# A three-stage routed kernel: one of three threshold comparisons on ScalarE, experts' lists in pairs, a constant loaded by DMA, filler matmuls on TensorE

**Profiler page.** The page is one execution under the profiler, slowest core; times in us unless marked ns, Lnnn a source line. Parts: engine busy times, 40 slices in busy tenths (PEclk is TensorE's granted clock), DMA queues, the critical chain, the costliest instruction groups (busy, mean ns, idle before and its releaser), DMA issues. The chain is left out here.

```text
span 964.9 us, 15090 instructions
## 1 busy us (share of the span) xinstructions
PE 788.9 (82%) x4624; PEld 461.8 (48%) x4624; DVE 588.1 (61%) x1326; ACT 457.7 (47%) x758; POOL 517.8 (54%) x440
## 2 busy tenths in 40 slices
PE   4579999999999999999999999831147999999760
PEld 1134455455455455455455445521146687777550
DVE  4257778788788788788788785338775223332120
ACT  3546766765765765765765764300002423333330
POOL 2545746746746746746745753011007646888875
PEclk7699999999999999999999999755556778889895
DMA  1000030010010010010010000010001223434432
GB/s 51 8 12 13 1 104 22 16 39 23 15 37 22 15 37 22 15 37 22 15 37 24 26 27 15 26 34 0 0 1 44 38 45 57 68 67 70 67 31 27
DMA packets 48267, 29.58 MB, mean 31 GB/s; under 512 B 10332, under 2 KB 43868, under 8 KB 48220
## 3 DMA queue, kind: packets, MB, share of 16 engines
q1 hardware_dynamic: 36956, 20.32, 7.7%
q0 software_dynamic: 11264, 8.66, 6.7%
HBM read 14.93 MB, written 13.83 MB: 30 GB/s over the span
## 5 line engine op out<-in xcount | busy, mean ns | idle before, releaser
L755 DVE TENSOR_REDUCE nmax<-scores 128x2 f32<-128x1024 f32 x128 | 151.4, 1218 | 18.8 <-PE scores L1025 17.4
L667 ACT ACTIVATE pT<-scores 128x1024 f32<-128x1024 f32 x128 | 129.8, 1038 | 62.8 <-PE scores L1042 61.7
L574 POOL TENSOR_TENSOR p_sum<-p_sum,pT 128x1024 f32<-128x1024 f32 x64 | 150.9, 2357 | 6.5 <-POOL p_sum L574 5.7
L1532 POOL DMA_INDIRECT out<-y,idx x64 | 101.8, 1591 | 45.1 <-DVE y L1611 20.8
L1524 POOL DMA_INDIRECT g_sb<-table_scratch,idx x64 | 65.3, 1020 | 92.3 <-issue 89.2
L582 POOL TENSOR_SCALAR rstd<-var 128x4 f32<-128x4 f32 x32 | 6.2, 193 | 192.8 <-DVE var L812 192.8
L565 POOL TENSOR_TENSOR p_sum<-pT 128x1024 f32<-128x1024 f32 x32 | 75.4, 2358 | 56.6 <-ACT pT L667 54.6
L1579 ACT ACTIVATE hT<-scores,b 128x512 f32<-128x512 f32 x64 | 42.8, 688 | 75.6 <-PE scores L1657 75.5
L1667 PE MATMUL tmisc<-w,hT 128*128 128x128 f32 x512 | 69.8, 303 | 2.3 <-ACT hT L1579 2.3
L1667 PEld LDWEIGHTS tmisc<-w,hT 128*128 128x128 f32 x512 | 69.1, 221 | 3.1 <-ACT hT L1579 2.6
L817 DVE TENSOR_SCALAR row<-h,mv,rstd 128x128 f32<-128x128 f32 x64 | 51.2, 859 | 26.0 <-POOL rstd L585 18.6
(11 more groups left out here) (180 smaller groups left out, 1577.3 us busy)
## 6 DMA issues: line engine op xcount, KB each, us to landing
table_scratch<-row SPq DMA_DIRECT2D x16, 272.0 KB, 2.4
xT<-in_x SPq DMA_DIRECT2D x16, 256.0 KB, 2.7
out<-h SPq DMA_DIRECT2D x16, 256.0 KB, 2.7
w<-in_w SPq DMA_DIRECT2D x16, 256.0 KB, 3.2
g_sb<-table_scratch,idx POOLq DMA_INDIRECT x64, 2.5
out<-y,idx POOLq DMA_INDIRECT x64, 3.3
logits_scratch<-lgT SPq DMA_DIRECT2D x15, 64.0 KB, 2.0
b<-in_b SPq DMA_DIRECT2D x8, 64.0 KB, 3.6
```

The lines of the kernel that those rows point to most:

```text
L574: nc.gpsimd.tensor_tensor(p_sum[:, 2 * p:2 * p + 2, :], p_sum[:, 2 * p:2 * p + 2, :], pT[:, kc, 2 * p:2 * p + 2, :], ALU.add).then_inc(sum ...
L667: nc.scalar.activation(pT[:, kc, 2 * p:2 * p + 2, :], s_ps[BANKS["P2", k][0] - 4][:, :, :], ACT.Exp, scale=SC_T).then_inc(p_ok, 1)
L755: nc.vector.tensor_reduce(nmax[:, at:at + 2], s_ps[BANKS["P1", k][0] - 4][:, :, :], AX.X, ALU.max, negate=True).then_inc(max_ok, 1)
L1532: nc.gpsimd.indirect_dma_start(out=out_rows, out_offset=bass.IndirectOffsetOnAxis(ap=idx[:, n // NT, n % NT, j:j + 1], axis=0), in_=y[n % ...
```

**Old kernel.**

| what | value |
|---|---|
| median of 3 runs | 963.8 us (961.59 to 964.9) |
| the profiled execution: its own time | 966.91 us |
| its span | 964.9 us |
| busy share of the span: PE, DVE, ACT, POOL | 82%, 61%, 47%, 54% |
| 656 to 707 us (search): PE busy, DVE busy, granted clock | 8.83 us, 40.26 us, 0.50 |
| 747 to 800 us: PE busy, POOL busy, granted clock | 50.24 us, 25.86 us, 0.74 |
| 875 to 965 us: PE busy, POOL busy, granted clock | 49.69 us, 64.97 us, 0.81 |
| one comparison with its count, 128x512 (DVE), mean | 743 ns, the next one starts 0.67 us after it |
| the Exp pass with its sum, 128x512 (ACT), mean | 722 ns and 186 ns for the sum's read |
| first gather issued, first scatter issued | 726.11 us, 750.1 us |

**Task.**

```python
x_flat = x.reshape(N, Dd)                      # layer norm of h, N = 8192, Dd = 128
logits = x_flat @ Wr                           # 8 experts
probs = jax.nn.softmax(logits, axis=0)         # over the tokens
vals, idx = jax.lax.top_k(probs.T, C)          # C = 1024 tokens for each expert
selected = x_flat[idx]
h = jax.nn.gelu(jnp.einsum('ecd,edf->ecf', selected, W1) + b1[:, None, :], approximate=False)
out_e = jnp.einsum('ecf,efd->ecd', h, W2) + b2[:, None, :]
weighted = vals[..., None] * out_e
output = jnp.zeros_like(x_flat).at[idx.reshape(-1)].add(weighted.reshape(-1, Dd))
```

**Modification.**

- The search runs on floats in place of bit patterns. The upper 16 bits of each probability, as a number, are searched in 7 steps, then a key made of both halves in 8 steps. In each step VectorE makes two of the three counts, and ScalarE the third, by Sign with the candidate as bias and a sum of the signs; the bounds that the sums are compared with follow from that (`PASS_AT`). Two small VectorE operations per step make the candidates where there were three.
- The tile of constants `iota` (128 x 64 x 64 bf16) is loaded by DMA during stage one; before, 64 GpSimd memsets wrote it at the start of the search.
- The lists are made in the groups (0), (1, 2), (3, 4), (5, 6), (7), two experts in one set of 64 matmuls with twice the columns on both sides.
- TensorE runs filler matmuls (128x256 fp32, `keep_warm`) whose results nothing reads: 4 at the start of stage two, 3 in each search step, 10 more up to the first list.
- Stage three is reordered: for each n, `hidden(n)`, `turn(n + 1)`, `output(n)`; lists after tiles 1, 3 and 6; VectorE's `result(n)` follows `copy_gT(n + 1)`.

```diff
@@ -40,8 +40,12 @@
 NF = F // P
 ROWS = P // NC
 TW = DM + E
-SEARCH_BITS = 30
+HIGH_BITS = 14
+SEARCH_STEP = [float(4 ** (HIGH_BITS // 2 - 1 - i)) for i in range(HIGH_BITS // 2)] \
+    + [float(4 ** (7 - i)) / 65536 for i in range(8)]
+SEARCH_UNIT = [1.0] * (HIGH_BITS // 2) + [1.0 / 65536] * 8
 LO, HI = 16, CAP // 16
+PASS_AT = [float(B * L - CAP)] * 2 + [float(B * L - 2 * CAP)]
 EPS = 1e-5
 SC_T = float(D) ** -0.5
 
@@ -130,9 +134,12 @@
     c["tok_col"] = np.tile(col.astype(np.float32).reshape(1, -1), (P, 1))
     c["tok_row"] = p.astype(np.float32)[:, None]
 
-    steps = np.array([[k << (SEARCH_BITS - 2 * i - 2) for k in (1, 2, 3)]
-                      for i in range(SEARCH_BITS // 2)], np.int32)
-    c["two_bits"] = np.tile(steps.reshape(1, -1), (P, 1))
+    c["search"] = np.tile(np.concatenate(
+        [(np.arange(1, 4) - 0.5 * SEARCH_UNIT[i] / SEARCH_STEP[i]) * SEARCH_STEP[i]
+         for i in range(len(SEARCH_STEP))] + [PASS_AT]).astype(np.float32)[None, :], (P, 1))
+    bits = (np.arange(HI, dtype=np.float32).view(np.uint32) >> 16).astype(np.uint32)
+    c["iota"] = np.repeat(bits * 65536 + bits, NC * B // 2).astype(np.uint32)\
+        .view(np.int32).reshape(1, -1)
     return c
 
...
                 for dst, n in ((group, "group"), (before, "before"), (expert, "expert"),
-                               (two_bits, "two_bits"), (tok_col, "tok_col"),
+                               (search, "search"), (tok_col, "tok_col"),
                                (tok_row, "tok_row")):
                     with nc.allow_non_contiguous_dma(reason="one column, once"):
                         sp.dma_start(dst[:, :], A[n]).then_inc(sel_in, 16)
+                sp.dma_start(iota[:, :, :].rearrange("p n c -> p (n c)").bitcast(I32),
+                             A["iota"].to_broadcast([P, HI * NC * B // 2])).then_inc(sel_in, 16)
...
-        hot_hi = [sb(f"hot_hi{s}", [P, HI, CB], BF16) for s in range(2)]
-        hot_lo = [sb(f"hot_lo{s}", [P, LO, CB], BF16) for s in range(2)]
-        hot_tok = [sb(f"hot_tok{s}", [P, 2, LO, CB], BF16) for s in range(2)]
-        idx_low = sb("idx_low", [HI, LO])
-        iota = sb("iota", [P, HI, CB], BF16)
+        hot_hi = [sb(f"hot_hi{s}", [P, 2, HI, CB], BF16) for s in range(2)]
+        hot_lo = [sb(f"hot_lo{s}", [P, 2, LO, CB], BF16) for s in range(2)]
+        hot_tok = [sb(f"hot_tok{s}", [P, 2, 2, LO, CB], BF16) for s in range(2)]
+        idx_low = sb("idx_low", [P, LO])
...
-        HOT_OPS = 4
-        LIST_OPS = 3
-        LIST_TURN = {2: 2, 3: 3, 4: 4, 6: 5, 8: 6, 10: 7}
-        HOTS_AFTER = {1: 3, 2: 4, 4: 5, 6: 6, 8: 7}
+        GROUPS = [(0,), (1, 2), (3, 4), (5, 6), (7,)]
+        GROUP_OF = {e: g for g, members in enumerate(GROUPS) for e in members}
+        HOTS_TO = [4 * sum(len(m) for m in GROUPS[:g]) for g in range(len(GROUPS) + 1)]
+        LISTS_TO = [3 * sum(len(m) for m in GROUPS[:g]) for g in range(len(GROUPS) + 1)]
+        LOW_AFTER = {0: 2, 2: 3, 5: 4}
+        HIGH_AFTER = {2: 2, 4: 3, 7: 4}
+        LIST_AFTER = {1: 2, 3: 3, 6: 4}
         list_bank = {0: s_ps[0][:, 0, :], 1: s_ps[0][:, 1, :]}
-        list_bank.update({e: m_ps[n % 2][:, :] for n, e in LIST_TURN.items()})
...
+        list_bank.update({g: m_ps[n % 2][:, :] for n, g in LIST_AFTER.items()})
+
+        N_STEPS, HIGH_STEPS = len(SEARCH_STEP), HIGH_BITS // 2
+
+        def one_column(src, e, n, at=slice(0, CB)):
+
+            return src[:, e * CB + at.start:e * CB + at.stop]\
+                .rearrange("p (a n) -> p a n", a=1).to_broadcast([P, n, at.stop - at.start])
+
+        def low_hots(dve, g):
+
+            s, members = g % 2, GROUPS[g]
+            if g >= 2:
+                dve.wait_ge(idx_ps, g - 1)
+            for i, e in enumerate(members):
+                nc.vector.tensor_tensor(hot_lo[s][:, i, :, :], iota[:, 0:LO, :],
+                                        one_column(lo_b, e, LO), ALU.is_equal)\
+                    .then_inc(hot_ok, 1)
+            dve.wait_ge(hot_ok, HOTS_TO[g] + len(members))
+            for i, e in enumerate(members):
+                nc.vector.tensor_tensor(hot_tok[s][:, i, 1, :, :], hot_lo[s][:, i, :, :],
+                                        one_column(col_b, e, LO), ALU.mult).then_inc(hot_ok, 1)
+
+        def high_hots(dve, g):
+
+            if g >= 2:
+                dve.wait_ge(idx_ps, g - 1)
+                for i, e in enumerate(GROUPS[g]):
+                    nc.vector.tensor_tensor(
+                        hot_hi[g % 2][:, i, :, at], iota[:, :, at],
+                        one_column(hi_b, e, HI, at), ALU.is_equal).then_inc(hot_ok, 1)
+
+        def row_hots(act, g):
+
+            s, n = g % 2, len(GROUPS[g])
+            if g >= 2:
+                act.wait_ge(idx_ps, g - 1)
+            act.wait_ge(hot_ok, HOTS_TO[g] + n)
+            nc.scalar.mul(hot_tok[s][:, 0:n, 0, :, :].rearrange("p e l n -> p e (l n)"),
+                          hot_lo[s][:, 0:n, :, :].rearrange("p e l n -> p e (l n)"),
+        def list_sums(pe, g):
+
+            s, n = g % 2, len(GROUPS[g])
+            pe.wait_ge(hot_p_ok, g + 1)
+                    pe.wait_ge(hot_ok, HOTS_TO[g] + (3 * n if at == 0 else 4 * n))
+                    list_bank[g][0:n * HI, 0:n * 2 * LO],
+                    hot_hi[s][:, 0:n, :, at].rearrange("p e n -> p (e n)"),
+                    hot_tok[s][:, 0:n, :, :, at].rearrange("p e t l -> p (e t l)"),
+        def list_out(dve, g):
+
+            dve.wait_ge(idx_ps, g + 1)
+            n = len(GROUPS[g])
+            ps = list_bank[g][:, 0:n * 2 * LO].rearrange("p (h t l) -> p h t l", h=n, t=2)
+            for i in range(n):
+                r = slice(i * HI, (i + 1) * HI)
+                nc.vector.tensor_copy(idx_low[r, :], ps[r, i, 0, :]).then_inc(idx_ok, 1)
+            dve.wait_ge(idx_ok, LISTS_TO[g] + n)
+            for i, e in enumerate(GROUPS[g]):
+                r = slice(i * HI, (i + 1) * HI)
+                for half in range(2):
+                    ls = slice(half * LO // 2, (half + 1) * LO // 2)
...
@@ -1303,10 +1328,8 @@
         @block.gpsimd
         def _(pool):
             nc.gpsimd.memset(ones[:, :], 1.0).then_inc(ones_ok, 1)
-            nc.gpsimd.memset(cur[:, :], 0).then_inc(ones_ok, 1)
-            pool.wait_ge(sel_st, 8)
-            for n in range(HI):
-                nc.gpsimd.memset(iota[:, n, :], float(n)).then_inc(iota_ok, 1)
+            for h in range(2):
+                nc.gpsimd.memset(cur[h][:, :], 0.0).then_inc(ones_ok, 1)
 
         @block.scalar
         def _(act):
@@ -1315,6 +1338,11 @@
             act.wait_ge(sel_st, 5)
             nc.scalar.activation(prob[:, :], lgs[:, :], ACT.Exp, bias=nmx[:, :],
                                  accum_out=zpart[:, :]).then_inc(sel_act, 1)
+            for i in range(N_STEPS):
+                act.wait_ge(cand_ok, i + 1)
+                x = high if i < HIGH_STEPS else key
...
+            bits = prob[:, :].bitcast(I32)
+            step(nc.vector.tensor_scalar(high_i[:, :], bits, 16, None, ALU.arith_shift_right))
+            step(nc.vector.tensor_copy(high[:, :], high_i[:, :]))
             dve.wait_ge(sel_pe, 3)
             step(nc.vector.reciprocal(rz8[:, :], m_ps[0][:, 16:16 + E]))
 
-
-
-
-            dve.wait_ge(ones_ok, 2)
-            n_steps = SEARCH_BITS // 2
-            step(nc.vector.tensor_copy(cand[:, :], two_bits[:, 0:3]))
-            for i in range(n_steps):
-                shift = SEARCH_BITS - 2 * i - 2
-                x, each = (prob_top, flags_b) if shift >= 16 else (prob, flags)
-                for k in range(3):
-                    nc.vector.tensor_scalar(each[:, k, :], x[:, :], cand[:, k:k + 1].bitcast(F32),
-                                            None, ALU.is_ge, ALU.add,
-                                            accum_out=count[:, k:k + 1]).then_inc(cand_ok, 1)
-                if i + 1 < n_steps:
-                    nc.vector.tensor_tensor(
-                        base[:, :], two_bits[:, 3 * i + 3:3 * i + 6],
-                        cur[:, :].to_broadcast([P, 3]), ALU.bitwise_or).then_inc(sel_st, 1)
+            dve.wait_ge(ones_ok, 3)
+            nc.vector.tensor_copy(cand[:, :], search[:, 0:3]).then_inc(cand_ok, 1)
+            dve.wait_ge(cand_ok, 1)
+            x, found = high, cur[0]
+            for i in range(N_STEPS):
+                if i == HIGH_STEPS:
+                    x, found = key, cur[1]
+                for k in range(2):
+                    nc.vector.tensor_scalar(flags[:, k, :], x[:, :], cand[:, k:k + 1],
+                                            None, ALU.is_lt, ALU.add,
+                                            accum_out=count[:, k:k + 1]).then_inc(count_ok, 1)
+                if i not in (HIGH_STEPS - 1, N_STEPS - 1):
+                    step(nc.vector.tensor_scalar(base[:, :], search[:, 3 * i + 3:3 * i + 6],
+                                                 found[:, :], None, ALU.add))
+                if i == 0:
```

(218 more changed lines are left out.)

27 lines of the change are left out of this document (removed).

**Outcome.** Run time went down by 2.6%.

The changed kernel takes 938.6 us (937.84 to 938.8, 4 runs) against 964.35 us (4 runs) for the kernel before: a ratio of 0.9736 with a 95% interval of 0.9715 to 0.9757. The profiled execution took 937.84 us, its span is 935.9 us. The profiled execution of the kernel before took 966.91 us, 2.6 us above that kernel's median, so the two traced spans lie 29.0 us apart and the medians 25.75.

What follows compares the result with a forecast made beforehand. Bounds named: the serial VectorE search, the way to the first list, then GpSimd's ordered indirect DMAs in stage three. Terms -5 - 13 + 2 - 2 + 5 - 14 = -27 us gave 936 us, range 925 to 950.

Steps and rivals of the forecast that it cites:

- Stage three: From the lists on: GpSimd waits 20.8 us for results of tiles; the new order takes back about 14.
- the first paired list delays the first tile: Start of stage three: more one-hots before the first tile and a longer sum than 7.19 us, about +5 us.
- The search: Serial VectorE chain before the lists: a step falls from 3.43 to 2.55 us, -13 us over 15 steps.
- 2 us of extras: In the search: about 2 us added for the casts, the key and a possible table load.
- The fillers: In each search step: three fillers take 1.3 us warm, 2.4 cold; warm they fit into the 2 us before the sum.
- The danger that it named: Search and stage three: clock stays 0.50, steps 3.1 us or more, stage three loses some 25; 970 us, slower 0.03.
- The first list: Behind the search: the first list may gain 2 us from a warm TensorE.
- The constant by DMA: Before the search: the tile loaded by DMA costs nothing there, against a 5.29 us copy beside GpSimd's writing; -5.1 us.

**Why the prediction was right in the time, and where its terms missed.**

**What caused the measured gain.** Two causes carry it. The larger one is stage three: GpSimd issues all gathers and scatters in one fixed order, and it had waited 20.8 us for results of tiles; with the new lists and the new order it waits 3.2 us. The kernel before with only these two changed took 947.13 us against 962.12, which is 15.0 us of the 25.75 measured (938.6 against 964.35), with its stretch from the first gather to the end at 220.4 us in place of 238.8. The second is the search: its 15 steps went from 51.3 to 38.3 us. With the third comparison back on VectorE the changed kernel took 947.79 us (1.5% under the kernel before, in place of 2.6%), and from the copy of the candidates to the end of the search 9.8 us more.

**Stage three: the mechanism was right, the gain under-sized.** The forecast was that the first paired list delays the first tile by 5 us and that 14 us of waits go. Measured: the first scatter came 25.7 us after the first gather, not 23.9, so 1.8 us; and 17.6 us of waits for results went. The delay is made up of 1.1 us for more one-hots between the two sets of sums (3.5 us in place of 2.4) and 2.3 us for the longer sums (9.47 us where one expert's take 7.21, so two for 1.3 times the price of one), less 1.7 us: tile 0's output started 6.3 us after its hidden layer, not 8.1, as its Gelu passes no longer stand behind the weights' Exp and a table load. The wait that mattered stood in one place: before the change two sets of sums (7.19 and 7.20 us) lay between the outputs of tiles 0 and 1, and GpSimd stood still for 13.65 us for tile 1. With lists of one expert in the new order the kernel took 942.89 us, and from the first gather to the end 227.1 us: the new order is worth 11.7 us, the pairing on top of it 6.4.

**The search: right in its main term.** Forecast: 2.55 us a step and 2 us of extras, together -11 us. Measured: 2.46 us a step, some 1.4 us of extras, -13.1 us. ScalarE's pass of 0.72 us with 0.19 us for its sum ends before VectorE's second comparison does. Of the 0.97 us that a step lost, 0.67 is the comparison, as forecast. Another 0.2 is the sum's matmul at the high clock (VectorE waits 0.41 us for it, 0.61 without fillers), which the forecast did not count, and the rest, some 0.1, the shorter chain of small operations, for which it had 0.19.

**The fillers: their own price was left out.** The forecast looked at whether they fit into a step, and at the high clock they did (1.54 us for three, beside a forecast of 1.3). In the first step, at 0.50, three took 2.91 us, beside a forecast of 2.4, which came from a hidden layer of 6.38 us whose granted clock was 0.57 in the mean. The danger that it named, a clock that stays at 0.50 under the fillers, did not come: over 664 to 695 us the granted clock was 1.00. The forecast missed the four at the start of the stage: they run at a granted clock of 0.50, take 3.78 us, and the first useful matmul stands behind them, so that VectorE waits 4.02 us in place of 0.84. Without any filler the kernel took 937.45 us, the same within the interval as with them: 2.8 us won at the start, 2.5 us lost in the search. The Trainium skill, "TensorE: Matmul & The Clock Gate", Part 1, says that the half clock is the default state and that activity releases it. The trace agrees: the granted clock was 0.50 through the search before the change and again without fillers, and 0.91 with them.

**The first list: wrong.** It was to gain 2 us from a warm TensorE. It took 7.22 us, as before (7.21), though the clock granted over it was 0.65 and not 0.50. In the kernel before, sets of 64 such matmuls took 7.1 to 7.2 us at granted clocks of 0.50, 0.67, 0.75 and 0.86 alike. Over this range the clock doesn't set the duration of these matmuls (64 columns of weights, 32 moving), so a warmer TensorE had nothing to give here.

**The constant by DMA: half right.** The copy of 128x3 numbers did fall from 5.29 to 0.17 us: it had lasted as long as GpSimd's 64 memsets beside it (5.25 us), and with the memsets put back it took 5.29 us again. The Trainium skill, "GPSIMD Engine Reference", Key points, says that GpSimd shares its SBUF interfaces with VectorE and that they contend when a VectorE instruction runs in a 2-port mode or has two SBUF inputs. The trace agrees that such a copy is held up; it doesn't show the mode. What the forecast missed is that a load of 1 MB isn't free. It stood in SyncE's queue ahead of the first row store; that store went out 3.7 us later, VectorE waited 5.68 us for it in place of 2.48, and the next input load was issued at 167.89 us, not 162.80. So -5.1 us in stage two were paid back with 5.1 in stage one: with the memsets back the kernel took 938.43 us, against 964.99 for the kernel before beside it, the same ratio within the interval. With the load issued behind the row store it took 931.34 us and the delay was gone, which shows the cause; its traced span is 8.0 us shorter than the changed kernel's, of which 5.3 us are this delay, and 3.1 us lie in a part of stage one whose length varies from run to run.

**Why the sum was close.** The terms forecast were -5, -11, -2, +5 and -14. The trace has -2.2 up to the first comparison, -13.1, 0, +1.8, -19.9, and +4.4 in stage one, together -29.0 us. The misses of the load, the fillers and the first list (about +9 us) were covered by what stage three and the search gave beyond their terms (about -11 us, the smaller delay of the first tile among it). The medians lie only 25.75 us apart, as the traced execution of the kernel before was 2.6 us slower than its median and that of the changed kernel 0.8 us faster. So the total came close in part by luck: misses of opposite sign cancelled.

**What to carry to other kernels.**

Where one engine issues transfers in a fixed order, look for the one result that it waits longest for, and at what the producing engine does just before it; here moving work out from there was worth more (11.7 us) than shortening it (6.4 us). Put large loads of constants behind, not ahead of, the first store that a tight loop waits for, and count the cost in the stage where the load runs. Fillers that hold up a clock should not stand ahead of the first useful matmul, and they help only matmuls whose duration follows the clock.

**What the runs showed of the hardware.**

- 64 matmuls of 64 weight columns and 32 moving ones (bf16, new weights each time) took 7.1 to 7.2 us at granted clocks of 0.50 to 0.86; with 128 and 64 columns 9.30 to 9.47 us at 0.50 to 0.64. Twice the columns on both sides cost 1.3 times as much.
- Behind such a set the next hidden layer (eight 128x512 fp32 matmuls) took 5.26 to 5.57 us in place of 3.45: the clock granted during the paired sums was 0.50 to 0.64, and during that hidden layer 0.66, although TensorE was busy without a gap in the sums.
- Three fp32 fillers of 256 columns took 2.91 us in the first step of the search (granted clock 0.50) and 1.54 us from the third on (1.00); the sum's pair of matmuls 0.59 and 0.38 us.
- A VectorE copy of 128x3 numbers took 5.29 us beside 64 back-to-back GpSimd memsets of 128x64 bf16 (5.25 us together) and 0.17 us without them.
- The last part of stage one, from the store of the 13th sequence's rows to the first reduction of stage two, took 74.2 to 78.5 us in eight traces with the same code there. What sets it was not found; it moves the time of a run by as much as the smaller terms above.
